# Reordering attention and routing ahead of a mixture of experts, with softmax weights divided later

## The edit

1. Batch 0's five projections come first; the queries of batches 1 to 3 are projected, squared and normalized behind them. The square root and the reciprocal run once for batch 0 and once for all.
2. The vector engine reads the logits directly in PSUM, without the copy `lg`. ScalarE writes the exponentials of all logits straight into the rows (`x1[:, t, XC:]`) and their sum over the six chosen into a new column `XS`. The division is done later, on the rows that the experts have loaded (`look`).
3. The rank matmuls take one more term, `drop` (minus 1024 on the diagonal times the mask), so that chosen places are told apart by a single comparison; `place` computes the slots from it in two passes over the ranks.
4. Shared expert: units 0 and 1 stay around batch 3's output projection, all others and all down projections come behind the last ranks.
5. The row scatters also wait for the exponentials; two weight loads and part of the token load are issued later.
6. In batch 2, the three elementwise products move from GpSimd to VectorE.

```diff
@@ sync
-            for kind in (KQ, KA, KK, KV, KG):
+            for kind in (KA, KK, KQ, KV, KG):
...
-            sp.wait_ge(sh_y_used, TT)
-            for j in range(WP - 2, WP):
-                load_weights(j)
             for j in range(UP, E // 2):
...
-                if WP <= j + 2 < E // 2:
-                    sp.wait_ge(ymm_ready, j + 2 - WP + 1)
+                if WP - 2 <= j + 2 < E // 2:
+                    if j + 2 < WP:
+                        sp.wait_ge(sh_y_used, TT)
+                    else:
+                        sp.wait_ge(ymm_ready, j + 2 - WP + 1)
                     load_weights(j + 2)
@@ gpsimd
                 pool.wait_ge(slot_ready, t // TB + 1)
+                pool.wait_ge(exp_ready, t // TB + 1)
                 for k in range(K):
                     spread(t, k, scattered)
-                if t == 0:
-                    gates(2)
@@ scalar, power
-                for i in range(TB):
-                    nc.scalar.activation(ex[:, i, :], lg[:, i, :], ACT.Exp,
-                                         bias=ntop[:, i:i + 1]).then_inc(exp_ready, 1)
+                for i in range(TB):
+                    t = b * TB + i
+                    nc.scalar.activation(x1[:, t, XC:XC + E], bank[5][:, i * E:(i + 1) * E], ACT.Exp, bias=ntop[:, i:i + 1])
+                    ins = nc.scalar.activation(ex[:, i, :], top[:, i, 0:K], ACT.Exp, bias=ntop[:, i:i + 1],
+                                               accum_out=x1[:, t, XS:XS + 1])
+                ins.then_inc(exp_ready, 1)
@@ tensor, logits and ranks
-                    pe.wait_ge(logit_copied, b)
+                    pe.wait_ge(exp_ready, b)
...
-                    last = mm(o, tri[:], mask[:, tile, :], start=True, stop=(tile == 0))
+                    mm(o, tri[:], mask[:, tile, :], start=True, stop=False)
                     for k in range(tile):
-                        last = mm(o, ones[:], mask[:, k, :], start=False, stop=(k == tile - 1))
+                        mm(o, ones[:], mask[:, k, :], start=False, stop=False)
+                    last = mm(o, drop[:], mask[:, tile, :], start=False, stop=True)
@@ tensor, order of the program
+            kind(0, *A_KIND)
+            kind(0, *K_KIND)
+            queries(0)
+            kind(0, *V_KIND)
+            kind(0, *G_KIND)
             pe.wait_ge(loaded[LCST], 16)
+            sum_squares(0)
+            queries(1)
+            pe.wait_ge(rsq_ready, 1)
+            pe.wait_ge(q_copied, 1)
+            spread_scale(0)
+            queries(2)
+            queries(3)
+            for b in range(1, B):
                 sum_squares(b)
+            attend(0)
...
+            for b in (1, 2):
+                kind(b + 1, *A_KIND)
+                attend(b)
+                kind(b + 1, *K_KIND)
+                turn_x1(b)
+                kind(b + 1, *V_KIND)
+                logits(b)
+                kind(b + 1, *G_KIND)
+                ranks(b)
             shared_both(0)
-            attend(2)
+            attend(B - 1)
             shared_both(1)
-            turn_x1(2)
-            logits(2)
-            shared_up(2, 0)
-            ranks(2)
-            shared_up(2, 1)
-            shared_both(3)
-            attend(3)
-            shared_both(4)
-            shared_both(5)
-            turn_x1(3)
-            logits(3)
-            shared_down(0)
-            shared_down(1)
-            ranks(3)
-            for u in range(6, 9):
+            turn_x1(B - 1)
+            logits(B - 1)
+            ranks(B - 1)
+            for u in range(2, 9):
                 shared_both(u)
-            for t in range(2, TT):
+            for t in range(TT):
                 shared_down(t)
@@ vector, place
-                dve.wait_ge(exp_ready, TB * (b + 1))
-                for i in range(TB):
-                    link(v.scalar_tensor_tensor(ex[:, i, :], ex[:, i, :], 1.0, mask[:, t0 + i, :], ALU.mult, ALU.mult,
-                                                accum_out=den[:, i:i + 1]))
-                link(v.reciprocal(den[:], den[:]))
-                for i in range(TB):
-                    link(v.tensor_scalar(x1[:, t0 + i, XC:XC + E], ex[:, i, :], den[:, i:i + 1], None, ALU.mult))
                 dve.wait_ge(rank_ready, b + 1)
                 rank = bank[0][:, 0:TB * E].rearrange("p (t e) -> p t e", t=TB)
-                link(v.scalar_tensor_tensor(fits[:, t0:t1, :], rank, P - 0.5, m, ALU.is_lt, ALU.mult))
-                v.tensor_tensor(place_v[:], cst[:, None, C_BASE:C_BASE + E].broadcast_to([P, TB, E]), rank,
-                                ALU.subtract).then_inc(rank_used, 1)
+                link(v.tensor_tensor(gap[:], cst[:, None, C_BASE:C_BASE + E].broadcast_to([P, TB, E]), rank, ALU.subtract))
+                v.scalar_tensor_tensor(place_v[:, t0:t1, :], rank, P - 0.5 - CHOSEN, gap[:], ALU.is_lt,
+                                       ALU.mult).then_inc(rank_used, 1)
                 dve.wait_ge(rank_used, b + 1)
-                link(v.tensor_tensor(place_v[:], place_v[:], fits[:, t0:t1, :], ALU.mult))
@@ vector, order of the program
+            for b in (1, 2):
+                gate_state(b)
+                prefix(b + 1)
+                moments(b)
+                norm(b)
+                recur(b + 1)
+                choose(b)
+                place(b)
+            gate_state(B - 1)
+            moments(B - 1)
+            norm(B - 1)
+            choose(B - 1)
+            place(B - 1)
+            for u in range(6):
+                shared_h(u)
@@ vector, look
+                link(v.tensor_scalar(share[:], xg[:, u:u + G, XS], 1.0, None, ALU.max))
+                link(v.reciprocal(share[:], share[:]))
+                link(v.tensor_tensor(wts[:, g * G:(g + 1) * G], wts[:, g * G:(g + 1) * G], share[:], ALU.mult))
```

More of the change, by code:

```diff
@@ L30 @@
 PMIN, PMAX = 1e-6, 1e6
-XC, XV, XI, XW = D, D + E, D + E + 8, D + E + 16
+XC, XV, XI, XS, XW = D, D + E, D + E + 8, D + E + 14, D + E + 16
 TOP = 2 * E * P
 MISS = 8192.0
+CHOSEN = 1024.0
 BIG = 3.0e38
@@ L59 @@
 QIN = (0, 6, 7, 4)
-QOUT = (0, 6, 7, 0)
+QOUT = (0, 0, 6, 4)
 def build(nc, x_tok, x_t, w_in, w_out, gate, w1, w2, gu, down, const, out):
@@ L78, in build @@
         xtok = sb("xtok", [P, TT, D])
+        drop = sb("drop", [P, P], BF16)
         xT = sb("xT", [P, B, DC, S])
@@ L108, in build @@
         left = sb("left", [P, TB, E])
-        lg = sb("lg", [P, TB, E])
         mask = sb("mask", [P, TT, E], BF16)
[L111 to L114, removed]
+        ex = sb("ex", [P, TB, K])
+        place_v = sb("place_v", [P, TT, E])
+        gap = sb("gap", [P, TB, E])
         slot = sb("slot", [P, TT * K], U32)
@@ L134, in build @@
         found = sb("found", [P, G])
+        share = sb("share", [P, G])
+        two = sb("two", [P, 1])
+        over_s = sb("over_s", [P, TT])
         wts = sb("wts", [P, E])
@@ L148, in build @@
         k_loaded = [sem(f"k_loaded{i}") for i in range(5)]
-        loaded = [sem(f"loaded{i}") for i in range(7)]
-        LX, LWOUT, LGATE, LGU, LDN, LCST, LDN2 = range(7)
+        loaded = [sem(f"loaded{i}") for i in range(8)]
+        LX, LWOUT, LGATE, LGU, LDN, LCST, LDN2, LX0 = range(8)
         warm = sem("warm")
@@ L176, in build @@
         logit_ready = sem("logit_ready")
-        logit_copied = sem("logit_copied")
         ntop_ready = sem("ntop_ready")
@@ L237, in _ @@
                          ).then_inc(rows_zeroed, 16)
+            sp.dma_start(xtok[:, TB:TT], tokens[:, TB:TT]).then_inc(loaded[LX], 16)
             sp.dma_start(guw[:], gu.rearrange("(c p) n -> p c n", p=P)).then_inc(loaded[LGU], 16)
@@ L353, in _ @@
             with pool.If(over > 0):
-                pool.wait_ge(over_zidx, 5)
+                pool.wait_ge(over_zidx, 7)
                 nc.gpsimd.memset(ysb[:, 0, :], 0.0).then_inc(over_zero, 1)
@@ L368, in _, with square_q, root_q @@
                 act.dma_start(xT[:, b], x_t[b].rearrange("p (c t) -> p c t", c=DC)).then_inc(x_loaded[b], 16)
-            act.wait_ge(warm, 1)
-            nc.scalar.activation(fstd[:, 0:1], fstd[:, 1:2], ACT.Sqrt)
-            for b in range(B):
+            act.wait_ge(warm, 2)
+            nc.scalar.activation(fstd[:, 0:1], fstd[:, 1:2], ACT.Sigmoid)
+            def square_q(b):
                 act.wait_ge(q_copied, b + 1)
                 nc.scalar.activation(sq[b], qn[b], ACT.Square).then_inc(q_squared, 1)
-            act.wait_ge(loaded[LCST], 16)
-            act.wait_ge(sumsq_ready, B)
-            nc.scalar.activation(msq[:], bank[5][:, 0:S], ACT.Sqrt, bias=cst[:, C_RMS:C_RMS + 1]).then_inc(msq_ready, 1)
+            def root_q(r, n):
+                act.wait_ge(loaded[LCST], 16)
+                act.wait_ge(sumsq_ready, n)
+                nc.scalar.activation(msq[r, :], bank[5][r, 0:S], ACT.Sqrt, bias=cst[r, C_RMS:C_RMS + 1]).then_inc(msq_ready, 1)
             def keep_a(b):
@@ L381, in keep_a @@
                 act.wait_ge(proj_ready, 4 * b + 1)
```

(168 more changed lines are left out.)

24 lines of the change are left out of this document (11 added, 13 removed).

## What the kernel has to compute

```python
# x: (4, 256, 256), float32; 1024 tokens of 256 features
proj = x @ w_in.T                                  # 256 -> 5 * 256
q, k, v, a, g = split(proj, 5)                     # each as 16 heads of 16
q = q * rsqrt(mean(q * q, axis=-1) + RMS_EPS)      # per head
k = tanh(k)
a = clip(sigmoid(a + 2.0), 0.6, 0.9995)
u = k * v
# per chunk of 64 tokens, carried from chunk to chunk:
#   prefix = cumprod(a); states = prefix * (state + cumsum(u / max(prefix, 1e-6)))
gate = sigmoid(g)
y = gate * (q * memory) + (1.0 - gate) * v
x = layernorm(x + y @ w_out.T)

# 64 experts of inner width 176, 6 chosen per token; shared expert of inner width 352
probs = softmax(x @ gate_w.T)
topk_w, topk_idx = top_k(probs, 6)
topk_w = topk_w / sum(topk_w)
routed = sum over the 6 chosen e of topk_w[e] * (silu(x @ w1[e].T) @ w2[e].T)
gg, uu = split(x @ shared_gate_up.T, 2)
shared = silu(gg) * uu @ shared_down.T
x = layernorm(x + routed + shared)
```

## Baseline

| | before |
|---|---|
| time, median of 3 runs | 280.11 us (279.46 to 281.29) |
| time of the profiled execution | 281.33 us |
| its span in the profile | 279.5 us |
| TensorE matmul busy | 211.0 us (75%) |
| VectorE busy | 126.3 us (45%) |
| ScalarE busy | 94.3 us (34%) |
| GpSimd busy | 127.6 us (46%) |
| input projections (L517), TensorE busy | 40.2 us |
| shared expert, up (L609) and down (L627), TensorE busy | 24.6 us and 10.9 us |
| routed experts' up projections (L716, L723) | 25.5 us and 14.5 us |
| HBM read and written | 46.70 MB and 28.70 MB |

### One profiled run, no edit

One profiled execution on the slowest core, in us unless ns is written; L12 is line 12 of the kernel. 1 busy time (PEld: TensorE's weight loads), 2 busy tenths in 40 slices (PEclk: granted clock), 3 DMA queues, 4 the chain that ended last, 5 costly groups with the idle time before them and its releaser, 6 DMA issues.

```text
span 279.5 us, 4056 instructions
## 1 busy us (share of the span) xinstructions
PE 211.0 (75%) x1332; PEld 163.2 (58%) x1332; DVE 126.3 (45%) x385; ACT 94.3 (34%) x177; POOL 127.6 (46%) x126
## 2 busy tenths in 40 slices
PE   3999879579498887729999999999999986910000
PEld 3877668465156656626788877777777764600000
DVE  0347958868677543233333222333333203014794
ACT  2253485426350830001332233333333351330024
POOL 3006145885775746720235555555555564550000
PEclk9999999959959999968999999999999999775555
DMA  7999999998432322569659999999999211188904
GB/s 262 328 436 424 431 413 380 410 361 286 156 109 86 128 100 99 176 214 337 213 163 357 389 378 340 363 370 363 349 386 361 77 65 55 49 291 306 369 7 150
DMA packets 30199, 73.61 MB, mean 263 GB/s; under 512 B 4584, under 2 KB 15450, under 8 KB 28512
## 3 DMA queue, kind: packets, MB, share of 16 engines
q1 hardware_dynamic: 24224, 57.71, 56.8%
q0 software_dynamic: 5376, 14.56, 13.9%
q10 hardware_dynamic: 576, 1.05, 1.1%
HBM read 46.70 MB, written 28.70 MB: 270 GB/s over the span
## 4 chain that ended last, share of the span: by engine, by line
PE 54%; DVE 16%; DMA 9%; issue 6%; another core or an unknown queue 6%; ACT 5%; POOL 2%; ACTq 0%; POOLq 0%; DVEq 0%
PE bank L730 10%; PE bank L716 7%; PE bank L517 7%; PE bank L736 7%; PE bank L609 6%; PE bank L723 6%; PE bank L701 4%; DMA shared_mem<-part_rows 4%; PE bank L627 3%; DMA part_rows<-shared_mem,rid 2%; ACT shared_mem L472 2%; PE bank L577 2%; DMA xg<-slot_rows 2%; DVE x L866 2%
## 5 line engine op out<-in xcount | busy, mean ns | idle before, releaser
L342 POOL DMA_INDIRECT part_rows<-shared_mem,rid x64 | 62.3, 973 | 67.0 <-ACT shared_mem L472 53.0
L321 POOL DMA_INDIRECT slot_rows<-x,slot x48 | 50.7, 1056 | 27.4 <-DVE slot L906 14.1
L988 DVE COPY shared_mem<-bank 128x512 f32<-128x512 f32 x32 | 21.9, 688 | 77.1 <-PE bank L701 67.3
L465 ACT ACTIVATE shared_mem<-bank 128x384 f32<-128x384 f32 x32 | 15.5, 491 | 87.9 <-PE bank L723 74.6
L517 PE MATMUL bank<-xT,win 128*128 128x256 f32 x160 | 40.2, 410 | 4.4 <-DMA xT<-x_t 4.4
L517 PEld LDWEIGHTS bank<-xT,win 128*128 128x128 f32 x160 | 32.5, 207 | 10.2 <-DMA win<-w_in 4.3
L716 PE MATMUL bank<-shared_mem,w1s 128*128 128x128 f32 x192 | 25.5, 283 | 8.0 <-DVE shared_mem L988 7.2
L472 ACT ACTIVATE shared_mem<-bank,wts 128x256 f32<-128x256 f32 x64 | 25.5, 476 | 11.2 <-PE bank L736 10.0
L716 PEld LDWEIGHTS bank<-shared_mem,w1s 128*128 128x128 f32 x192 | 23.6, 198 | 9.3 <-issue 9.2
L730 PE MATMUL bank<-w2s,shared_mem 128*128 128x256 f32 x96 | 24.5, 393 | 4.2 <-ACT shared_mem L465 1.8
L609 PE MATMUL bank<-x1T,guw 128*128 128x256 f32 (+3 forms) x72 | 24.6, 487 | 2.1 <-DVE hsh L914 1.5
(11 more groups left out here) (131 smaller groups left out, 266.3 us busy)
## 6 DMA issues: line engine op xcount, KB each, us to landing
slot_rows<-xg SPq DMA_DIRECT2D x1, 10752.0 KB, 36.0
xg<-slot_rows SPq DMA_DIRECT2D x32, 336.0 KB
w2s<-w SPq DMA_DIRECT2D x24, 384.0 KB
w1s<-w SPq DMA_DIRECT2D x24, 352.0 KB
hsh<-w SPq DMA_DIRECT2D x4, 384.0 KB
hsh<-w SPq DMA_DIRECT2D x4, 352.0 KB
win<-w_in SPq DMA_DIRECT2D x5, 256.0 KB, 6.9
xT<-x_t ACTq DMA_DIRECT2D x4, 256.0 KB, 5.8
```

What stands on the lines that cost most here:

```text
L321: nc.gpsimd.indirect_dma_start(rows_dram, bass.IndirectOffsetOnAxis(ap=slot[:, n:n + 1], axis=0), x1[:, t, :], None, bounds_check=E * P - ...
L342: nc.gpsimd.indirect_dma_start(part_dram, bass.IndirectOffsetOnAxis(ap=rid[:, e:e + 1], axis=0), ysb[:, e % U, :], None, bounds_check=T * ...
L988: v.tensor_copy(xgT[:, j % UP, :], bank[j % 2][:, 0:2 * D]).then_inc(xt_copied, 1)
```

## Expected

The prediction took the front part as the bound, where vector-engine routing, scatters and TensorE's shared expert meet: shared expert to 114.5 us plus 2 us gives the flag at 116.5 against 123.3, 7 us less, so 273 us, range 266 to 280.

## On the chip

Change in run time: +4.8%.

The changed kernel takes 294.34 us (median of 10 runs, 292.06 to 296.93), the kernel before 279.92 us (10 runs) in the same job: 1.0485 times as long, 95% interval 1.0439 to 1.0532. The forecast was 273 us, faster.

The account below looks back on a forecast made before the run.

Parts of the forecast that it names:

- Batch 0's state comes about 6 us earlier: Start of the front part: three of four query projections and the square-sum wait leave batch 0's path, about 6 us, an estimate.
- The loop gets 2 us shorter per batch, batch 3's slots come 14 us behind its state, near 89 us: VectorE's attention and routing loop: 2 us less per batch, 6 in all; batch 3's state near 75 us, slots near 89.
- Behind the last ranks the shared expert takes 27.3 us: TensorE before the flag: 16.4 us of up and 10.9 us of down projections remain, from 87 us to 114.5 us.
- The way to the other side: Loop keeps 19.6 us per batch, TensorE's waits lose their filler: flag near 125 us, time 282 us; slower over 1%: 0.08.
- The experts' stage and the tail: Behind the flag: both stay as they are; three small vector instructions per group of four experts are hidden.

## Review

### Why the prediction was wrong

The forecast was a gain of 7 us; the kernel lost 4.8%. The main cause: the changed order puts most of the shared expert behind the last routing step, and that step comes no earlier for it. The shared expert had filled waits of TensorE that now stay empty. TensorE's idle time up to its count matmul, the end of its part before the experts, rose from 20.7 to 35.8 us, and the count matmul ended 21.6 us later. In the kernel before the flag that lets the experts start had come 6.7 us behind that matmul, in the changed one 0.6 us; so the flag came 15.5 us later, at 138.84 instead of 123.30 us. Two runs show it. With the order of batches 1 to 3 and of the shared expert put back, and all else of the change kept, the kernel took 1.0005 times the time of before, with 19.5 us of idle time. With the shared expert's placement alone moved in the old kernel, it took 1.0334 times the time of before, 9.5 us more, with 35.5 us of idle time.

**Batch 0's state comes about 6 us earlier.** Wrong in size. The last step to batch 0's gated state moved from 28.29 to 26.01 us, by 2.3 us. Its output projection did not gain at all: it began at 29.58 us instead of 29.04, since the projections of the queries of batches 2 and 3 and the remaining square sums, 16 and 12 matmul records, now stand directly ahead of it on TensorE. The second reciprocal on VectorE (1.75 us) and the scaling of three batches' queries (1.85 us) stand ahead of the norm. Batch 0's slots came at 45.08 us instead of 43.05.

**The loop gets 2 us shorter per batch, batch 3's slots come 14 us behind its state, near 89 us.** This is the step that failed. From the state of batch 0 to that of batch 3 the step per batch was 19.6 us before and 21.2 us after ((89.54 - 26.01) / 3). The 14 us stood in the forecast without a reason for being less than the 17.7 us of before; they measured 17.2 us. The last slots came at 106.72 us instead of 104.84. Shorter VectorE work was not worth anything where VectorE waited: ahead of the last placing it stood idle for 5.5 us, 3.5 before. In seven profiles of six kernels that differ in the order of work the last slots came between 103.98 and 106.72 us. In one more kernel, the changed one with half of batch 2's row scatters held back, they came at 99.79 us, and the wait was 0.69 us. So the start of the last placing has to do with the run of twelve scatters, 1.28 us apart, that goes on ahead of it; I had counted the scatters only as a bound on their own end. Whether they also set the pace of batches 1 and 2 is not shown.

**Behind the last ranks the shared expert takes 27.3 us.** Mis-sized by 10 us (27.3 us from 87 us on end at 114.3, not at 114.5). From the end of the last rank matmul at 100.5 us to the end of the down projections at 138.0 us it took 37.5 us: 7.1 us in which TensorE waited for a bank (the product that frees it stands behind the last placing on VectorE), 19.9 us of up projections, with a wait of 3.0 us among them, instead of 16.4 us, and 10.4 us of down projections instead of 10.9. So the busy time was about right, and what was missing are the two waits, 10.1 us. I took the busy time of work that used to be interleaved as its time back to back. It has its own chain there, TensorE to ScalarE to VectorE and back, with only two banks each for gate and up, and VectorE and ScalarE started late in it: VectorE stood idle for 5.5 us ahead of the last placing, behind which its products stand, and for 4.6 us again near the end of the last run of scatters.

**The way to the other side**, at a chance of 0.08 for any loss over 1%, was named with the right mechanism: if the loop keeps its pace, the filler of TensorE's waits is missed. It was sized at 282 us, with slots at 97 us (its own terms give 95 with the 14 us, 99 with the 17.7 us of before) and a flag at 125 us; it had only the loop fail, and kept the 6 us at batch 0 and the 27.3 us behind the ranks. The measured values in their place (ranks at 100.5 us, 37.5 us behind them, under 1 us for the flag) give the flag at 138.84 us.

**The experts' stage and the tail** stayed as they are, as forecast, with one exception: 3.0 of the 15.5 us came back behind the flag. In the kernel before, 5.58 us of its chain behind the flag were a wait for the second pair's rows, and the changed kernel's chain has no such wait.

**The clock** was not in the forecast. The granted clock from 48 to 80 us was 0.76 of full speed instead of 0.85 (0.84 in a second profile of the changed kernel), and the output projections of batches 1 and 2, behind waits of 3.53 and 2.92 us, ran at its lower level, 1.2 GHz (3.78 us each instead of 1.99). The Trainium skill (TensorE: Matmul & The Clock Gate, "Part 1: The HAM clock gate") says that activity releases a throttle and idleness brings it back; the trace agrees. With matmuls that nobody reads put into those waits the clock was 0.95, and the time, 1.0425 against 1.0470 and 1.0485 for the changed kernel, was the same within its interval. Ahead of the last slots the low clock was a companion of the loss and not its cause. Behind the 7.1 us wait it adds about 2 us, an estimate, to the shared expert's stretch, and no run took that away.

What stays open: the 1.5% between the placement alone and the whole change, which may come from the order of batches 1 to 3 or from comparing runs of different jobs, and what holds VectorE, ScalarE and TensorE during long runs of scatters.

### What to carry to other kernels

Before work is moved out of the waits of the engine that ends the stage, show that the chain it is moved behind ends earlier; if that end stays, the moved work lengthens the stage by all that exceeds what its engine had to spare at the end (here 6.7 us ahead of the flag, used up by an end that came 21.6 us later). Size the moved work by its own chain in its new place, and not by the busy time it had while others filled its gaps. And before counting on a shorter loop, find what its longest wait is for: cutting instructions of an engine that waits there brings nothing.

### What the runs showed of the hardware that was not expected

**Runs of indirect DMAs on GpSimd and waits elsewhere.** In the kernel before, the changed one (twice) and four variants of them (order put back, shared expert moved, two products first, matmuls that nobody reads added), VectorE began the last placing 1.7 to 2.1 us after the end of GpSimd's last scatter instruction of batch 2, whatever the order of the work, though no semaphore ties them and TensorE's ranks had ended 3.9 to 5.1 us before. The same distance shows behind batch 3's scatters: in the kernel before VectorE began the count 1.95 us after the last one ended, in the changed kernel ScalarE began its next activation 1.9 us after it, in both profiles. With only six scatters of batch 2 ahead of the last placing, VectorE started as soon as TensorE's ranks allowed. With 18 in a row later on, VectorE and TensorE waited 7.34 and 5.79 us, and the profile names no releaser but "issue". It is no rule for every run of twelve: in the kernel before, batch 1's placing began at 64.01 us, 0.5 us before the last scatter of batch 0 ended and after a wait of 0.15 us. Spans on GpSimd are rough, and no row names the mechanism.

**Two engines at one port.** In the kernel before, two normalizing instructions of batch 1 took 4.82 us on VectorE while GpSimd ran three products. This is that timeline:

```profile
51.80 4.82 DVE L866 TENSOR_SCALAR x<-res,mv,rstd 128x256 f32<-128x256 f32 x2
52.76 1.28 POOL L313 TENSOR_TENSOR shared_mem<-shared_mem 128x512 f32<-128x512 f32 x1
53.97 1.28 POOL L315 TENSOR_TENSOR shared_mem<-shared_mem 128x512 f32<-128x512 f32 x1
55.19 1.27 POOL L317 TENSOR_TENSOR shared_mem<-shared_mem 128x512 f32<-128x512 f32 x1
56.63 1.01 POOL L321 DMA_INDIRECT slot_rows<-x,slot  x1 [0.17 <-issue]
```

In the changed kernel, where these products run on VectorE, the same two took 0.78 us:

```profile
54.00 0.78 DVE L872 TENSOR_SCALAR x<-res,mv,rstd 128x256 f32<-128x256 f32 x2
```

VectorE's pair ends at 56.62 us, just behind GpSimd's last product (56.46 us). The first of the pair took 0.41 us, so the second, recorded from 52.13 us on, took 4.49 us. The Trainium skill (SBUF — State Buffer, "SBUF: two separate sides") describes a port pair that the two engines share by an exclusive lock, the loser blocked for the whole instruction. The trace agrees that one is blocked while the other works; here VectorE's instruction waited through three of GpSimd's, although its record starts 0.6 us before the first of them. Its removal is worth 4.0 us on VectorE at that place, and the slots of batch 1 still came at 65.84 us instead of 65.51.
